# Flamingo block on one core: attention stage with per-batch key loads, unrolled steps and two-bank maxima

## The diff under test

The table of places becomes fractional places of four tables, with small corrections for each engine, and the steps are unrolled. Only the keys of batch 0 are made ahead; those of batches 1 to 3 are projected, padded, split, stored and loaded within even steps, into one of two `k_st` that serves both maxima and scores. Queries go through DRAM (`query_rows`) in four stores and six loads a chunk, into one of three `q_st`. Maxima read two pairs of heads in one reduction (640 elements a partition) from two neighbouring banks `SM` (in the first step `S` and `SM` by turns); scores use the two banks `S`. The value banks, the last group of values (`PV3`, `PC3`, `OT3`) and the output projection move: sums are transposed within the `PV` bank, the last group goes into the next step. The shared expert's weights are loaded in step 5 and their high parts are made in the last step. Some loads go from ScalarE's queue.

```diff
-PLACES = {
+EARLY = {
+    "S1": (-1, -1, -1, 0), "A1": (0.97,), "P1": (3.62,), "L1": (2, 2, 3, 3), "N0": (4.21,), "N1": (5.2,),
+    "Q0": (7.2,), "Q1": (9.2,), "QW0": (7.63,), "QR0": (10.56,), "QW1": (10,), "QR1": (10.67,),
 }
+FRONT = {
+    "SA": (0.3, 1.25, 2.2, 3.15, 4.1, 5.05, 6, 6.95, 7.9, 8.85, 9.8, 10.75, 11.7, 12.91, 13.6, 14.55), "MT": (16.52,),
+    "MD": (17.98,),
+}
+BACK = {
+    "ST": (0, 1, 2, 3, 4, 5, 6, 7, 8, 9, 10, 11, 12, 13, 14, 15, 16, 17, 18, 19), "PV": (6.66, 11.4, 16.57),
+    "PC": (6.4, 11.36, 16.94), "OT": (7.76, 12.01, 17.55), "NM": (6.97, 12.28, 17.6), "C0": (13.66,), "XB": (0.87,),
+    "ZS": (0.44,),
+}
...
+KEYS = {
+    "CT": (0.23,), "KB": (5.2,), "KS": (6.18,), "KD": (9.05,), "VB": (8.08,),
+}
...
         T0, T1, M, PV = ps("T0"), ps("T1"), ps("M"), ps("PV")
-        S = [ps(f"S{i}") for i in range(4)]
+        S, SM = ps("S", 2), ps("SM", 2)
...
+        def max_unit(v):
+            return v % 8 // 2, v // 8 * HALF_PAIRS + v % 2 * 2
+
+        def max_banks(n, v):
+            return S if n == 0 and v % 2 else SM
...
+                def store_keys(b):
+                    sp.wait_ge(kh_ready, b + 1)
+                    sp.dma_start(key_rows[0, :, :, b, :].rearrange("(c j) r n -> (j r) c n", c=2), raw(kh[:])
+                                 ).then_inc(k_stored, 16)
...
+                def load_keys(b):
+                    if b >= 2:
+                        sp.wait_ge(st_done, 20 * 2 * (b - 1))
+                    sp.wait_ge(k_stored, 32 * (b + 1))
+                    for part, src in enumerate((0, 1, 0)):
+                        sp.dma_start(
+                            raw(k_st[b % 2][QUAD * part:QUAD * (part + 1), :]).rearrange(
+                                "r (p n) -> r p n", n=KW)[:, :, 0:2 * KP],
+                            key_rows[src, :, :, b, :].rearrange("p r n -> r p n")).then_inc(kst_loaded[b % 2], 16)
...
                         if kind == "SA":
                             t, p = max_unit(u)
-                            dve.wait_ge(sa_done, 32 * n + u + 1)
+                            dve.wait_ge(sa_done, 16 * n + u + 1)
...
-                            v.reduce_max(mx[:, t, :, p], S[banks[kind, u]][:, 0:2 * KP].rearrange(
-                                "p (k i) -> p i k", i=2), AX).then_inc(sa_read, 1)
+                            v.reduce_max(mx[:, t, :, p:p + 2], max_banks(n, u)[:].rearrange(
+                                "p (b n) -> p b n", b=2)[:, :, 0:2 * KP].rearrange("p b (k i) -> p i b k", i=2), AX).then_inc(sa_read, 1)
...
                         if kind == "SA":
                             t, p = max_unit(u)
+                            after(pe, sa_read, u - 1 if n == 0 else 16 * n + u)
                             if u == 0:
-                                pe.wait_ge(kmax_loaded, 16 * (b + k + 1))
+                                pe.wait_ge(kst_loaded[n // 2 % 2], N_KDMA * (n // 4 + 1))
...
+                            for i in range(2):
+                                first = (p + i) * KW
+                                last = mm(max_banks(n, u)[:, i * CH:i * CH + 2 * KP], q_st[n % 3][0:ROWS, p + i, t * P:(t + 1) * P],
+                                          k_st[n // 2 % 2][0:ROWS, first:first + 2 * KP], start=True, stop=True)
+                            last.then_inc(sa_done, 1)
                         if kind == "ST":
                             g, i = u // 5, u % 5
+                            keys = k_st[q // 2 % 2]
+                            bank = S[:, u % 2 * CH:(u % 2 + 1) * CH]
...
+                            after(pe, probs_ready, 20 * q + u - 1)
...
-                run_steps(pe, step)
+                for q in range(-2, NCH + 1):
+                    step(q)
```

More of the change, by code:

```diff
@@ L18 @@
 EPS = 1e-5
-PLACES = {
[7 rows of a table removed]
-}
[L32 to L62, removed]
@@ new lines, with step_events @@
+LATER = {
+    "PE": {},
+    "ACT": {"CT": 0.03},
+    "DVE": {"W1": 0.03, "W0": 0.51},
+    "POOL": {},
+    "SP": {"MD": 0.73},
+}
+def step_events(q, chunks, engine):
+    tables = []
+    if 0 <= q + 2 < chunks:
+        tables.append(EARLY)
+    if 0 <= q + 1 < chunks:
+        tables.append(FRONT)
+    if 0 <= q < chunks:
+        tables.append(BACK)
+    if 0 <= q - 1 < chunks:
+        tables.append(PREV)
+    placed = [(place, kind, u) for table in tables for kind, places in table.items() for u, place in enumerate(places)]
+    if q >= 0 and q % 2 == 0 and q + 2 < chunks:
+        placed += [(KEYS[kind][0], kind, q // 2 + 1) for kind in ("KB", "KS", "KD", "VB")]
+    if 0 < q < chunks and q % 2 == 0:
+        placed.append((1.5, "VD", q // 2))
+    return [(kind, u) for place, kind, u in sorted(placed, key=lambda e: e[0] + LATER[engine].get(e[1], 0))]
@@ L91, in flamingo_block @@
     REM = SK - P
+    RP = KP - P
     T = B * SQ
@@ L96, in flamingo_block @@
     HALF = P // 2
+    KW = 2 * KP + HALF
+    HV = HD + 1
     SCALE = float(HD) ** -0.5
@@ L182, in flamingo_block @@
         assert place["q_st1"] == place["q_st0"] + 4 * KC * 2 * SH
+        q_st.append(over("shared_w", 0, "q_st2", [ROWS + 2, PAIRS, CH], F32R))
+        at = PAIRS * CH
+        kf = over("shared_w", at, "kf", [P, 2, KP])
+        kh, kl = (over("shared_w", at + (2 * n + 1) * 2 * KP, f"k{n}", [P, 2, 2 * KP], F32R) for n in range(2))
+        assert at + 5 * 2 * KP <= KC * 2 * SH + HT * D
         wq_sb, wk_sb, wv_sb = (sb(n, [P, KC, H, HD]) for n in ("wq_sb", "wk_sb", "wv_sb"))
@@ L268, in flamingo_block, with query_bank, keys_of, group_pairs @@
         logits_read, route, bias_loaded = sem("logits_read"), sem("route"), sem("bias_loaded")
-        kf_padded, k_stacked = sem("kf_padded"), sem("k_stacked")
         mask_step = sem("mask_step")
         s12_hi_ready, s3_hi_ready = sem("s12_hi_ready"), sem("s3_hi_ready")
[L273 to L277, removed]
-        ROUTE = 11
[L280 to L296, removed]
+        N_QDMA = 16 * 3
+        N_KDMA = 16 * 3
+        N_VDMA = 16 * 4
+        N_REST = 16 * (2 * KC + 3)
+        IDENT, CONSTS = 2, 14
+        ROUTE = 11
         def raw(ap):
             return ap.bitcast(F32)
+        def max_unit(v):
+            return v % 8 // 2, v // 8 * HALF_PAIRS + v % 2 * 2
+        def max_banks(n, v):
+            return S if n == 0 and v % 2 else SM
+        def query_bank(e, c):
+            return T1 if e == 0 and c else M
+        def keys_of(p):
+            first = p * KW
+            if p < HALF_PAIRS:
+                return first, first + 2 * P
+            return first + 2 * RP, first - HALF
+        def group_pairs(g):
+            return g, HALF_PAIRS + g
         with nc.Block() as block:
@@ L343, in place_queries @@
-                def place_queries(n, k, c, back):
-                    if back:
-                        sp.wait_ge(st_done, 20 * n - 10 * (1 - c))
-                        sp.sem_inc(sp_holds, 1)
-                    sp.wait_ge(ql_ready, 2 * n + 3 + c)
-                    for part, src in enumerate((qh, qh, ql)):
-                        for j in range(HALF_PAIRS):
-                            sp.dma_start(raw(q_st[k][QUAD * part:QUAD * (part + 1), c * HALF_PAIRS + j, :]),
-                                         raw(src[QUAD * j:QUAD * (j + 1), c, :])).then_inc(q_loaded[k][c], 16)
@@ new lines, in load_queries @@
+                def load_queries(e, c):
+                    half = slice(c * HALF_PAIRS, (c + 1) * HALF_PAIRS)
+                    if e >= 3:
+                        sp.wait_ge(st_done, 20 * (e - 2))
+                    sp.wait_ge(q_stored[c], 32 * (e + 1))
+                    for part, src in enumerate((0, 0, 1)):
+                        sp.dma_start(raw(q_st[e % 3][QUAD * part:QUAD * (part + 1), half, :]),
+                                     query_rows[e, src, half].rearrange("j r n -> r j n")
+                                     ).then_inc(q_loaded[e % 3][c], 16)
@@ new lines, in load_remaining_values @@
+                def load_remaining_values(b):
+                    after(sp, pv_done, 8 * b)
+                    sp.wait_ge(v_kept, 2 * (b + 1))
+                    for j in range(4):
+                        at = HALF * (j // 2) + j % 2
+                        first = 8 * (j // 2) + j % 2
+                        sp.dma_start(v_rem[at:at + 2 * REM - 1:2, :, QUAD * j:QUAD * j + HV],
+                                     v_rest[:, first:first + 7:2, :]).then_inc(v_loaded, 16)
+                load_x(0, 1, x_loaded[0])
@@ new lines, in _ @@
+                for w_sb, w, done in ((wk_sb, wk, wk_loaded), (wv_sb, wv, wv_loaded)):
+                    for kc in range(KC):
+                        act.dma_start(w_sb[:, kc], w[:, kc * P:(kc + 1) * P, :].rearrange("h p d -> p h d")
+                                      ).then_inc(done, 16)
+                    if w is wk:
+                        act.dma_start(bk_sb[:], bk.rearrange("(c h) d -> (h d) c", c=2), allow_slow_non_contiguous=True
```

(163 more changed lines are left out.)

540 lines of the change are left out of this document (260 added, 280 removed), and 11 rows, old and new, of tables (PLACES, PREV).

## The computation

```python
x = x + tanh(g_xattn) * attention(layernorm(x), ctx)     # x: 4 x 1024 x 256, ctx: 4 x 154 x 256, 16 heads of 16
x = x + tanh(g_ffn) * ffn(layernorm(x))
# attention: q, k, v projections with bias; softmax(q k^T / sqrt(16)) v; output projection + bo
# ffn: shared SwiGLU expert (hidden 1024) + 16 routed experts (hidden 256), top 2 by sigmoid(x router_w) + bias
```

## Where the time went without the edit

| | |
|---|---|
| time, median of 3 runs | 972.19 us (968.44 to 976.74) |
| span of the profiled execution | 1076.1 us |
| PE busy | 847.1 us (79%) |
| VectorE busy | 543.3 us (50%) |
| ScalarE busy | 321.8 us (30%) |
| mean granted TensorE clock | 0.884 |

### Profiler output for the unedited kernel

One profiled execution on the slowest core, in us unless ns is written; L12 is line 12 of the kernel. 1 busy time (PEld: TensorE's weight loads), 2 busy tenths in 40 slices (PEclk: granted clock), 3 DMA queues, 4 the chain that ended last, 5 costly groups with the idle time before them and its releaser, 6 DMA issues.

```text
span 1076.1 us, 15461 instructions
## 1 busy us (share of the span) xinstructions
PE 847.1 (79%) x4180; PEld 639.4 (59%) x4181; DVE 543.3 (50%) x1333; ACT 321.8 (30%) x608; POOL 283.4 (26%) x357
## 2 busy tenths in 40 slices
PE   5469889889889848839659938988947999999930
PEld 4136556556555536728548817866836888888820
DVE  3376657758758464504214302422375555555537
ACT  2015435445444533203113202312361222222200
POOL 3010101101101100560730370055061444444420
PEclk9868989999989978959769957998888999999975
DMA  7782853553552419621100210021161323333359
GB/s 134 187 225 59 235 142 103 133 139 106 132 141 89 139 40 331 118 79 59 54 25 19 83 49 24 0 98 39 51 90 50 98 97 97 97 97 97 97 165 333
DMA packets 123665, 117.09 MB, mean 109 GB/s; under 512 B 47855, under 2 KB 105319, under 8 KB 123623
## 3 DMA queue, kind: packets, MB, share of 16 engines
q1 hardware_dynamic: 114663, 97.67, 33.3%
q0 software_dynamic: 8960, 18.92, 5.2%
HBM read 57.06 MB, written 45.95 MB: 96 GB/s over the span
## 4 chain that ended last, share of the span: by engine, by line
PE 46%; issue 8%; DVE 4%; DMA 2%; SPq 1%; ACT 1%; DVEq 0%; POOL 0%; POOLq 0%; ACTq 0%
PE bank L1492 12%; PE bank L1493 12%; PE bank L1494 12%; PE bank L1565 6%; DVE w_lo L1411 2%; PE bank L1542 2%; PE bank L1558 2%; DMA w<-y_rows 1%; DVE x_sb L1400 1%; DVE x_sb L1475 1%; DMA y_rows<-ys,tile_home 0%; SPq L1148 0%; DMA xT<-xn2T_cols 0%; DVEq L1475 0%; ACT act_s L1260 0%
## 5 line engine op out<-in xcount | busy, mean ns | idle before, releaser
L1373 DVE TENSOR_TENSOR act_s<-act_s,bank 128x512 f32<-128x512 f32 x64 | 44.0, 687 | 203.5 <-ACT act_s L1260 156.7
L742 DVE TENSOR_REDUCE mx<-S 128x2 f32<-128x320 f32 x256 | 110.2, 481 | 26.2 <-PE S L905 26.1
L1221 POOL DMA_INDIRECT y_rows<-ys,tile_home x80 | 79.0, 987 | 133.7 <-DMA y_rows<-ys,tile_home 98.7
L1492 PE MATMUL bank<-xT_hi,s_hi 128*128 128x512 f32 x256 | 106.1, 414 | 9.9 <-issue 8.8
L1493 PE MATMUL bank<-xT_lo,s_hi 128*128 128x512 f32 x256 | 105.8, 413 | 9.8 <-issue 9.8
L1494 PE MATMUL bank<-xT_hi,s_lo 128*128 128x512 f32 x256 | 105.0, 410 | 7.5 <-issue 7.4
L558 ACT ACTIVATE probs<-S 128x512 f32<-128x512 f32 x160 | 91.9, 602 | 56.0 <-PE S L916 46.0
L1260 ACT ACTIVATE act_s<-bank 128x512 f32<-128x512 f32 x64 | 38.2, 598 | 231.8 <-remote 131.4
L1201 POOL DMA_INDIRECT slots_x<-w,idx x64 | 62.9, 982 | 162.2 <-DMA w<-xn_rows 140.8
L905 PE MATMUL S<-k_max,q_st 96*128 96x320 f32 x256 | 77.4, 368 | 24.8 <-DMA k_max<-stacks 18.8
L1492 PE MATMUL bank<-s_hi,act_hi 128*128 128x256 f32 x256 | 75.8, 296 | 25.7 <-issue 23.5
(11 more groups left out here) (161 smaller groups left out, 1628.3 us busy)
## 6 DMA issues: line engine op xcount, KB each, us to landing
slots_x<-zeros SPq DMA_DIRECT2D x8, 1280.0 KB, 5.5
xs<-slots_x SPq DMA_DIRECT2D x80, 128.0 KB
q_st<-qh SPq DMA_DIRECT2D x128, 64.0 KB, 2.5
w<-y_rows SPq DMA_DIRECT2D x16, 512.0 KB, 8.2
w<-in_L_ffn_routed_w_dram SPq DMA_DIRECT2D x4, 1792.0 KB, 16.6
x_sb<-in_x_dram SPq DMA_DIRECT2D x4, 1024.0 KB, 7.8
q_st<-ql SPq DMA_DIRECT2D x64, 64.0 KB, 2.0
xn_rows<-xn2c SPq DMA_DIRECT2D x8, 512.0 KB, 2.7
```

Of the source, the lines that this page charges most:

```text
L742: v.reduce_max(mx[:, t, :, p], S[banks[kind, u]][:, 0:2 * KP].rearrange("p (k i) -> p i k", i=2), AX).then_inc(sa_read, 1)
L1221: pool.indirect_dma_start(out=y_rows, out_offset=bass.IndirectOffsetOnAxis(ap=tile_home[i][:], axis=0), in_=ys[i][:], in_offset=None).then ...
L1492: mm(out_, lhs_hi, rhs_hi, start=start, stop=False)
```

## Timing with the edit

Run time went up by 2.6%.

The kernel got slower: 998.0 us (median of 4 runs, 994.35 to 1003.27) against 973.6 us for the kernel before (median of 4), ratio 1.0255 with a 95% interval of 1.0216 to 1.0294. The prediction was 943 us, in a range of 920 to 966.

The account below looks back on a forecast made before the run. Bounds: a transfer chain before the first attention step, then the matrix engine in eight steps. About 27 us off the start, steps even, 2 us off the end: 29 off 972 gives 943 us, range 920 to 966.

Parts of the forecast that it names:

- called them even: Eight attention steps, 290 us: the change neither shortens nor lengthens them, plus or minus 12 us.
- The start gains 27 us: Before the first attention step: a shorter transfer chain brings the first scores from 80.94 to near 53 us, about 27 us gained.
- The first maxima were expected near 30 us: Start: first maxima matmul near 30 us instead of 56.01, without the twelve transfer issues (13 us) and the queries' wait.
- The stretch between first maxima and first scores: Start: the maxima and the hop through mT, 25 us before, stay about 23 us.
- Key and value projections that move in cost about 1 us a step: In the attention steps: key and value projections moving in add about 1 us a step to TensorE's matmuls.
- A turn of the two banks fits, so the steps are even: In the steps: sixteen turns of the shared maxima banks take 26 of 36.6 us, fitting with little slack beside other VectorE work.
- The double read was expected at 0.75 us: VectorE in the steps: one read of both maxima banks takes about 0.75 us, from 404 ns for a single read.
- The sum, 1.6 to 1.7 us a turn and 26 us of a step: In the steps: double read, two matmuls of 349 ns and hand-overs make a turn; sixteen turns fill 26 of 36.6 us.
- The counter-case that the prediction named: In the steps: 128 turns each stall TensorE 0.35 us behind busy VectorE, 45 us back, about 988 us; slower had chance 0.07.
- Three query and two key buffers remove waits: In the steps: three query buffers and two key buffers remove waits, set against added projections; no separate size given.
- 2 us off at the end: At the end: 2 us gained because the shared weights are split earlier.

## Looking back

### Why the prediction was wrong

The main cause of the slowdown: the rewrite bought 12 us before the steps and paid 39 us in them, where the prediction had called them even. Most of the payment is two costs on TensorE's own path. One is the turn of the two banks that hold the maxima. TensorE waits until VectorE has read them before it writes them again, and it waited 19.5 us for those reads (5.9 us in the kernel before). With reads cut to a tenth of the keys the kernel took 985.6 us where the full one took 1003.6 us on the same chip; by the ratios to the kernel before, 17 us. That is an upper bound, as such reads also free VectorE; the waits alone differ by 13.6 us. The other is the key and value work of batches 1 to 3. Left out, with all chunks on batch 0's keys, the kernel took 987.0 us; by the ratios 14 us. Either figure is good to some 7 us by the intervals. Both left out, and the shared weights split at the very end as before, it took 966.2 us, 1.0% under the kernel before. The rest of the 39 us is mostly the last chunk's step, 10 us longer than before with neither maxima nor key work in it; the cause of that was found in part only.

Point by point, in the order of the prediction:

1. *The start gains 27 us.* The direction held, the size did not: 12 us. The first maxima were expected near 30 us and came at 39. ScalarE now issues weight loads itself, and its first copy, of the transposed context on which the keys hang, ran at 17.59 us instead of 7.51 us; the queries, going out to DRAM and back, landed last. The stretch between first maxima and first scores was expected to stay about 23 us and took 30.7 us. Its last hop, the row maxima's transfer, alone kept TensorE idle for 8.4 us (5.0 us in the kernel before). The copy in the kernel before:

```profile
7.51 0.42 ACT L496 COPY ctxT<-T 128x308 f32<-128x308 f32 x1 [5.40 <-PE T L771]
```

2. *Key and value projections that move in cost about 1 us a step,* some 8 us in all, set against the waits that more buffers remove. This term was mis-sized: 14 us. Before, the values of all batches were projected from 32.45 to 40.69 us, while transfers were on their way, and TensorE still stood idle for 15.3 us behind them, ahead of the first maxima, so that part was nearly free. Now the work stands in steps in which TensorE is busy 35 of 41 us. Steps 2 and 4, which make keys, had 38.9 and 40.1 us of busy TensorE against 35.4 to 36.7 in their neighbours, and were 44 and 46 us long; without the work they took 40.9. I priced the work itself, by its share of a step, and not the place from which it came, nor the wait of 2.6 us for a new batch's values that it brings. The row of the kernel before:

```profile
32.45 8.24 PE L791 MATMUL S<-wv_sb,ctxT 128*128 128x256 f32 x32
```

3. *A turn of the two banks fits, so the steps are even.* This is the step that failed most: the steps took 332.0 us where they had taken 292.7. The double read was expected at 0.75 us and took 0.82. The sum, 1.6 to 1.7 us a turn and 26 us of a step, set the turn against the whole step. As an average it fits: 93 of the 112 turns in the steps made TensorE wait for nothing that the trace counts. At the other 19 it waited 1.0 us each. The sum left out that both engines work in order: a read that stands behind something else on VectorE stops TensorE at the next pair of matmuls, and all behind it. During those 19.5 us VectorE was in the read itself for some 12 us and in other work for some 9, the low parts of the queries (3.0) and the splitting of the keys (1.9) above all (worked out from the trace; its instructions overlap a little). The counter-case that the prediction named, a stall of 0.35 us at each of the 128 turns and 988 us, is this mechanism, spread evenly; that its time is near the measured one is in part luck, as it counted neither the smaller gain at the start nor the full price of the key work. Releasing each bank by itself, with single reads, brought only 4 to 7 us and left 14.1 us of waiting. The kernel before passed the same 32 maxima and 20 scores through four banks in turn. Whether more banks, or other places for the work that stands ahead of the reads, would take the waits away was not tried.

4. *Three query and two key buffers remove waits.* They did: in steps 1, 3 and 5 the kernel before lost up to 3.0 us to transfers, the kernel after nothing, and those steps came out level (41 to 42 us). In place of the transfers TensorE waited 2.6 to 2.7 us in each of them for the maxima's reads.

5. *2 us off at the end.* Right in size, 2.2 us, but not by the reason given, that the shared weights are split earlier: with the split put back at the end, the end took 26.0 to 27.6 us, and with the early split 26.0 to 27.8. The size was luck. The late split took 3 to 6 us off the whole, which the intervals don't separate from nothing.

What stays open: without the key work, with short reads and with the late split the last chunk's step still takes 29 us against 21, and the eight steps are no shorter than before. Part of that step's length is work that changed its place: 12 transposes of the sums (3.5 us), 8 of them after the division, stand in it that the kernel before makes ahead of its first exponential or behind its last. Part is a slower clock (granted 0.89 in the kernel after, 1.00 before). In those steps sums, their transposes and the division share one bank, group after group; whether that is the reason was not tried.

### What to carry to other kernels

Work that is moved out of a prologue is priced by what bounds the place where it lands, and its gain by what the prologue waits for without it: 14 us of cost here against a start that gained 12. When two engines hand a buffer to and fro in order, a turn that fits on average is not enough: look for the places where the reader has something else ahead of the read. Here 93 of 112 turns cost nothing and 19 cost 1.0 us each. That the double read was the cheaper one (819 against 960 ns) did not help. And before a single step's length is explained, profile the same kernel twice: one step took 36.9 us in one profile and 31.3 us in the next, with as much waiting (5.3 and 5.7 us) and another clock.

### What the hardware showed that was not expected

Splitting the keys on VectorE begins with two scalar multiplications of 128x320. At the start they took 0.69 us together. Within a step the first of them took 2.46 us, beside an addition of GpSimd that had begun 0.08 us earlier and ended 0.19 us before it (timeline of the kernel after):

```profile
21.84 0.69 DVE L626 TENSOR_SCALAR k<-kf,head_mask 128x320 fp32r<-128x320 f32 x2 [10.55 <-POOL kf L467]
```

```profile
170.46 2.35 POOL L485 TENSOR_TENSOR x_sb<-x_sb,bo_sb 128x1024 f32<-128x1024 f32 x1
170.54 2.46 DVE L626 TENSOR_SCALAR k<-kf,head_mask 128x320 fp32r<-128x320 f32 x1 [0.66 <-POOL kf L467]
```

The other two batches met the same addition, with 2.43 and 2.46 us. So the key work held VectorE some 2 us longer than its own length, in the middle of the maxima. The Trainium skill, "SBUF — State Buffer", section "Who interferes with whom", says that a VectorE instruction in a two-port mode, which a `tensor_scalar` can enter, contends with GpSimd for a shared pair of ports: whoever issues first has it for the whole instruction, and the other is blocked entirely. This trace agrees: the later one took 2.46 us and ended just after GpSimd's. In which mode it ran the trace does not say.

TensorE's clock also differed between profiles of one kernel. The granted clock over the last chunk's step was 0.72 in one profile of the kernel after and 0.89 in the other, between the levels of 1.2 and 2.4 GHz (0.5 and 1.0); the step was 36.9 and 31.3 us long. In the slow one a block of four transposes took 0.66 us at 386.7 us and the next one 1.11 us at 388.0 us; ahead of them TensorE had waited 1.6 us for `xn2c`. The other profile has the same wait of 1.6 us and the same change, from 0.69 to 1.11 us, in that step. There the clock came back sooner: the next block of four took 0.66 us again, at 392.8 us, where it still took 1.11 us in the slow profile:

```profile
394.08 1.11 PE L870 MATMUL PV<-ident,oT 128*128 128x128 f32 x4 [0.25 <-ACT oT L530]
```
